# Four edge passes: sums taken group by group inside the TensorE turn, nine chunks instead of eight looked up on TensorE, and relation one-hots on ScalarE

**Profiler page.** One profiled execution on the slowest core, in us unless ns is written; L12 is line 12 of the kernel. 1 busy time (PEld: TensorE's weight loads), 2 busy tenths in 40 slices (PEclk: granted clock), 3 DMA queues, 4 the chain that ended last, 5 costly groups with the idle time before them and its releaser, 6 DMA issues. The chain is left out here.

```text
span 6296.3 us, 117277 instructions
## 1 busy us (share of the span) xinstructions
PE 4522.5 (72%) x27831; PEld 3245.9 (52%) x27832; DVE 4197.0 (67%) x7109; ACT 2868.7 (46%) x6167; POOL 3607.8 (57%) x2792
## 2 busy tenths in 40 slices
PE   1257775666657777776777657777777799999995
PEld 0246654545535555553666546665655555555552
DVE  5754443433347777775444367777777899999998
ACT  2345543444422222221555345555555555555553
POOL 1068873666646555552778677777777044444442
PEclk9998886777767777776888789999999899999997
DMA  2433332334332222222333233333333222222221
GB/s 93 164 70 76 77 72 63 93 90 93 91 79 64 63 64 64 64 64 52 74 75 75 69 55 64 65 65 64 65 65 64 60 65 67 66 66 66 67 66 28
DMA packets 389511, 448.14 MB, mean 71 GB/s; under 512 B 159350, under 2 KB 342778, under 8 KB 389345
## 3 DMA queue, kind: packets, MB, share of 16 engines
q1 hardware_dynamic: 308710, 424.52, 24.3%
q0 software_dynamic: 79200, 22.93, 5.6%
q10 hardware_dynamic: 1560, 0.18, 0.0%
HBM read 392.51 MB, written 52.05 MB: 71 GB/s over the span
## 5 line engine op out<-in xcount | busy, mean ns | idle before, releaser
L620 POOL DMA_INDIRECT work<-table,work x1155 | 1418.8, 1228 | 919.5 <-issue 549.1
L1589 PE MATMUL bank<-msplit,work 125*128 125x208 bf16 x7920 | 1012.9, 305 | 231.9 <-ACT work L701 188.2
L605 POOL DMA_INDIRECT ring<-table,stage x825 | 997.4, 1209 | 307.3 <-issue 304.8
L1589 PEld LDWEIGHTS bank<-msplit,work 125*128 125x128 bf16 x7920 | 899.6, 120 | 326.8 <-issue 165.7
L642 POOL DMA_INDIRECT wide<-x_table,wide x495 | 608.2, 1229 | 506.1 <-ACT wide L666 303.4
L666 ACT ACTIVATE wide<-wide 125x240 f32 (+2 forms) x715 | 319.2, 447 | 1048.0 <-DVE wide L1009 336.8
L1366 DVE TENSOR_TENSOR_SCAN work<-work,carry,bank 128x375 f32<-128x375 f32 x600 | 563.6, 982 | 249.6 <-issue 239.4
L1599 PE MATMUL bank<-wide 125*128 x2700 | 427.2, 200 | 389.5 <-issue 344.3
L662 POOL TENSOR_TENSOR work<-work 125x768 f32<-125x768 f32 x200 | 364.5, 1823 | 570.8 <-ACT work L874 570.8
L1599 PEld LDWEIGHTS bank<-wide 125*128 125x128 bf16 x2700 | 263.9, 98 | 573.3 <-issue 502.4
L1732 PE MATMUL bank<-work 125*125 125x512 f32 x1200 | 549.3, 594 | 0.0
(11 more groups left out here) (251 smaller groups left out, 8449.8 us busy)
## 6 DMA issues: line engine op xcount, KB each, us to landing
wide<-S_dram SPq DMA_DIRECT2D x240, 480.0 KB, 3.7
work<-pen_dram SPq DMA_DIRECT2D x300, 187.5 KB, 3.3
work<-key_dram SPq DMA_DIRECT2D x165, 250.0 KB
work<-in_dst_flat SPq DMA_DIRECT2D x200, 183.1 KB
work<-ef_parts SPq DMA_DIRECT2D x500, 72.5 KB
S_dram<-work SPq DMA_DIRECT2D x60, 480.0 KB, 2.5
wide<-rel_dram SPq DMA_DIRECT2D x55, 468.8 KB, 3.6
ef_parts<-wide SPq DMA_DIRECT2D x330, 58.6 KB
```

Source lines behind the costliest of these rows:

```text
L605: pool.indirect_dma_start(out=ring[:, k, 0:width], out_offset=None, in_=source, in_offset=bass.IndirectOffsetOnAxis(ap=stage[:, k:k + 1].b ...
L620: pool.indirect_dma_start(out=tring[par][:, NT + k, :], out_offset=None, in_=source, in_offset=bass.IndirectOffsetOnAxis(ap=tstage[par][:, ...
L1589: ins = mm(bank[:, j % 4, c * 256:c * 256 + UW], oh[par][:, m, (2 * j + c) * P:(2 * j + c) * P + 128], parts[:, q, m, :, :].rearrange("p f ...
```

**Old kernel.**

| what | before |
|---|---|
| median of the measured runs | 6292.53 us |
| profiled execution: time, span | 6298.17 us, 6296.3 us |
| PE, DVE, ACT, POOL busy | 72%, 67%, 46%, 57% of the span |
| stretch 360 to 980 us (l0a): PE, DVE, ACT, POOL busy; clock | 468.39, 273.43, 300.46, 456.52 us; 0.81 |
| stretch 980 to 1805 us (l0b) | 514.03, 321.32, 354.85, 479.12 us; 0.72 |
| stretch 1850 to 2930 us (l1) | 788.82, 817.23, 310.92, 603.66 us; 0.74 |
| stretch 2960 to 3590 us (l2) | 470.44, 302.62, 305.04, 470.90 us; 0.80 |
| one-hots on ScalarE, 1000 wide: Abs L697, Relu L701, mean of one | 1115 ns, 1120 ns |
| one-hots on ScalarE, 750 wide (L754, L758), mean of one, 2200 to 2600 us | 912 ns |
| relation one-hots on VectorE (L1068), mean of one, 2200 to 2600 us | 817 ns |
| six stores of feature parts (L470), one turn of l0b | 2.78 us |

**Reference program.**

```python
h = x @ W1                                                    # L0, twice
out = segment_sum(norm[:, None] * h[row], col)
...
h_src = h[src]                                                # L1
e = concat([h_src @ Ws.T, he @ Ws.T, h[dst] @ Ws.T], 1) @ Wa.T
msg = einsum('ei,eio->eo', h_src, W_rel[rel_type]) * e
h_out = segment_sum(msg, dst)
...
out = segment_sum(x[src] * edge_probs[:, None] * weight, dst) # L2
...
ex = exp(e2 - segment_max(e2, dst)[dst])                      # L3
ft = segment_sum(e1 * ex / segment_sum(ex, dst)[dst], dst)
```

**Patch.** A plain pass looks up 9 chunks on TensorE, in five sets of which the last holds one, and gathers 6. The fifth set shares bank 0 with the first, so that the first look-up of a turn waits for the last product of the turn before, and VectorE makes that product after the second rest. The sums of block b are taken during turn b + 3, one group after each look-up (l1: after the weight sets 1 to 5), instead of all together after turn b + 2; each group loads its own places. On the SyncE queue of the plain passes the load of the keys goes ahead of the load of the destination one-hots. The relation one-hots are made by two ScalarE activations (Abs, Relu), between the one-hots and the copy of the rows, instead of one VectorE comparison.

```diff
-NT = 8
+NT = 9
 ND = SLOTS_PER_TURN - NT
-SETS = NT // 2
+SETS = (NT + 1) // 2
...
                         features_in(it * 2 + (j + 2), j)
+                        key(it * 2 + (j + 5))
                         dst_onehots(it * 2 + (j + 2), j)
-                        key(it * 2 + (j + 5))
...
+                def relations(it, par, before):
+                    act.wait_ge(u_rrow, it * 16 + 16)
+                    if before:
+                        act.wait_ge(u_w, it * WSETS - WSETS)
+                    nc.scalar.activation(rel_oh[par][:, 0:SLOTS * P], rel_row[0:R, 0:SLOTS * P], ACT.Abs, scale=-1.0, bias=pcol[0:R, :]).then_inc(u_rabs, 1)
+                    act.wait_ge(u_rabs, it + 1)
+                    nc.scalar.activation(rel_oh[par][:, 0:SLOTS * P], rel_oh[par][:, 0:SLOTS * P], ACT.Relu, scale=-1.0, bias=one_col[0:R, :]).then_inc(u_roh, 1)
+
...
                     if rows:
+                        relations(it, par, not (first or second))
                         act.wait_ge(u_dma[par], half * (16 * ND1) + 16 * ND1)
...
                 def mult(it, par, j):
+                    n_of = min(2, NT - 2 * j)
                     q = it * SETS + (sets + j)
                     dve.wait_ge(t_te, q + 1)
                     dve.wait_ge(t_red, q + 1)
                     if j == 0:
                         dve.wait_ge(t_mask, it + (turns + 1))
-                    source = bank[0:P, j % 4, :].rearrange("p (g w) -> p g w", g=2)[:, :, 0:UW].rearrange("p g (f t) -> p g f t", f=F)
-                    v.tensor_tensor(picked[j], source, mask[par][:, 2 * j:2 * j + 2, :].unsqueeze(2).to_broadcast([P, 2, F, TH]), ALU.mult).then_inc(t_pick, 1)
+                    source = bank[0:P, j % 4, 0:n_of * 256].rearrange("p (g w) -> p g w", g=n_of)[:, :, 0:UW].rearrange("p g (f t) -> p g f t", f=F)
+                    v.tensor_tensor(picked[j][:, 0:n_of], source, mask[par][:, 2 * j:2 * j + n_of, :].unsqueeze(2).to_broadcast([P, n_of, F, TH]), ALU.mult).then_inc(t_pick, 1)
 
                 def reduce(it, par, j):
                     dve.wait_ge(t_pick, it * SETS + (sets + j + 1 + SETS))
-                    ins = v.tensor_reduce(tring[par][:, 2 * j:2 * j + 2, :], picked[j], X, ALU.add)
+                    n_of = min(2, NT - 2 * j)
+                    ins = v.tensor_reduce(tring[par][:, 2 * j:2 * j + n_of, :], picked[j][:, 0:n_of], X, ALU.add)
                     ins.then_inc(t_red, 1)
 
                 def high(it):
...
                         feature_rest(it - 1, 1 - par, False)
+                    mult(it, par, 4)
                     reduce(it, par, 3)
+                    reduce(it, par, 4)
...
-                def relations(it, par, before=True):
-                    dve.wait_ge(u_rrow, it * 16 + 16)
-                    if before:
-                        dve.wait_ge(u_w, it * WSETS - WSETS)
-                    v.tensor_scalar(rel_oh[par][:, 0:SLOTS * P], rel_row[0:R, 0:SLOTS * P], pcol[0:R, :], None, ALU.is_equal).then_inc(u_roh, 1)
...
-                        if n == 2 and look:
-                            relations(it, par, not first)
...
+                def sum_group(b, slot, turns_in, landings, j):
+                    row, at = ring_of(PE, b * PARTS + j, 1)[0], slots_of(PE, b * PARTS + j, 1)[0]
+                    if j == 0:
+                        pe.wait_ge(u_Sin[slot], landings + 16)
+                        pe.wait_ge(u_lo, turns_in + 2)
+                    for k in range(G):
+                        ins = mm(acc1[:, ds(at, AW1)], Sb1[slot][0:P, j * G + k, :],
+                                 V1[:, ds(row + k, 1), :, :].rearrange("p c q f -> p (c q f)"), start=False, stop=False, skip_group_check=True)
+                    if j == PARTS - 1:
+                        ins.then_inc(u_sum, 1)
+
                 def sum_block(b, slot, turns_in, landings):
-                    pe.wait_ge(u_Sin[slot], landings + 16)
-                    pe.wait_ge(u_lo, turns_in + 2)
-                    rows, at = ring_of(PE, b * PARTS, PARTS), slots_of(PE, b * PARTS, PARTS)
                     for j in range(PARTS):
-                        for k in range(G):
-                            ins = mm(acc1[:, ds(at[j], AW1)], Sb1[slot][0:P, j * G + k, :],
-                                     V1[:, ds(rows[j] + k, 1), :, :].rearrange("p c q f -> p (c q f)"), start=False, stop=False, skip_group_check=True)
-                    ins.then_inc(u_sum, 1)
+                        sum_group(b, slot, turns_in, landings, j)
...
-                def turn(it, par, look=True, weigh=True):
+                def turn(it, par, *summed, look=True, weigh=True):
                     for j in range(WSETS):
                         if j % 2 == 0 and j // 2 < SETS1 and look:
                             look_up(it, par, j // 2)
                         if weigh:
                             weights(it - 1, 1 - par, j)
+                        if summed and 1 <= j <= PARTS:
+                            sum_group(*summed, j - 1)
 
...
-                sum_block(0, 0, 0, 0)
                 with pe.Fori(0, (TURNS - 3) // 2) as it:
                     for j in range(2):
-                        turn(it * 2 + (j + 3), 1 - j)
-                        sum_block(it * 2 + (j + 1), 1 - j, it * 2 + (j + 1), it * 16 + 16 * j)
-                turn(TURNS, 1, look=False)
+                        turn(it * 2 + (j + 3), 1 - j, it * 2 + j, j, it * 2 + j, it * 16)
+                turn(TURNS, 1, TURNS - 3, 0, TURNS - 3, 8 * (TURNS - 3), look=False)
...
-                    pe.wait_ge(t_pick, it * SETS + (sets + j + 1))
-                    for c in range(2):
+                    freed = {0: 0, 4: 1}.get(j, j + 1 - SETS)
+                    pe.wait_ge(t_pick, it * SETS + (sets + freed + SETS))
+                    for c in range(min(2, NT - 2 * j)):
...
+                def sum_group(b, slot, turns_in, landings, j):
+                    group, tile = groups_of(PE, b * PARTS + j, 1)[0], tiles_of(PE, b * PARTS + j, 1)[0]
+                    if j == 0:
+                        pe.wait_ge(t_Sin[slot], landings + 8 * blocks + 16)
+                        pe.wait_ge(t_lo, turns_in + (turns + 2))
+                    for k in range(G):
+                        ins = mm(acc[:, ds(tile * AW, 3 * F)], Sb[slot][0:P, j * G + k, :],
+                                 V[:, ds(group * G + k, 1), :, :].rearrange("p c q f -> p (c q f)"), start=False, stop=False, skip_group_check=True)
+                    if j == PARTS - 1:
+                        ins.then_inc(t_sum, 1)
+
                 def sum_block(b, slot, turns_in, landings):
-                    pe.wait_ge(t_Sin[slot], landings + 8 * blocks + 16)
-                    pe.wait_ge(t_lo, turns_in + (turns + 2))
-                    groups, tiles = groups_of(PE, b * PARTS, PARTS), tiles_of(PE, b * PARTS, PARTS)
                     for j in range(PARTS):
-                        for k in range(G):
-                            ins = mm(acc[:, ds(tiles[j] * AW, 3 * F)], Sb[slot][0:P, j * G + k, :],
-                                     V[:, ds(groups[j] * G + k, 1), :, :].rearrange("p c q f -> p (c q f)"), start=False, stop=False, skip_group_check=True)
-                    ins.then_inc(t_sum, 1)
-
-                def turn(it, par):
+                        sum_group(b, slot, turns_in, landings, j)
+
+                def turn(it, par, *summed):
                     for j in range(SETS):
                         look_up(it, par, j)
+                        if summed:
+                            sum_group(*summed, j)
...
-                sum_block(0, 0, 0, 0)
                 with pe.Fori(0, (TURNS - 3) // 2) as it:
                     for j in range(2):
-                        turn(it * 2 + (j + 3), 1 - j)
-                        sum_block(it * 2 + (j + 1), 1 - j, it * 2 + (j + 1), it * 16 + 16 * j)
+                        turn(it * 2 + (j + 3), 1 - j, it * 2 + j, j, it * 2 + j, it * 16)
+                sum_block(TURNS - 3, 0, TURNS - 3, 8 * (TURNS - 3))
```

More of the change, by code:

```diff
@@ L64 @@
 assert TURNS % 2 == 1 and PIECE * TURNS == C * F and TURNS % RING == 5 and SLOTS * (RING // 2) >= T * G
-assert SLOTS == SLOTS_PER_TURN and NT % 2 == 0 and SETS == 4 and HALVES * TH >= T and BLOCKS % 4 == 0
+assert SLOTS == SLOTS_PER_TURN and SETS == PARTS and HALVES * TH >= T and BLOCKS % 4 == 0
 assert STEPS % 2 == 0 and STEPS % B_SLOTS == 0 and T % PER_BANK == 0 and (TURNS - 1) * PARTS % 2 == 0
@@ L348, in build @@
         f_in, f_out = [sem(f"f_in{i}") for i in range(2)], [sem(f"f_out{i}") for i in range(2)]
-        u_row, u_rrow, u_oh, u_abs, u_roh, u_mask = (sem(f"u_{x}") for x in ("row", "rrow", "oh", "abs", "roh", "mask"))
+        u_row, u_rrow, u_oh, u_abs, u_rabs, u_roh, u_mask = (sem(f"u_{x}") for x in ("row", "rrow", "oh", "abs", "rabs", "roh", "mask"))
         u_te, u_pick, u_red, u_w, u_prod, u_msum = (sem(f"u_{x}") for x in ("te", "pick", "red", "w", "prod", "msum"))
@@ L1117, in rest2, with turn @@
```

(6 more changed lines are left out.)

**Outcome.** Run time went down by 3.2%.

The changed kernel took 6089.76 us (median of four runs, 6088.23 to 6090.17) beside 6293.71 us for the kernel before on the same chip, a ratio of 0.9676 with a 95% interval of 0.9659 to 0.9692. The profiled execution has a span of 6088.3 us; the one before had 6296.3 us.

A forecast was written before the change was run, and what follows sets the result against it. GpSimd was to bound l0a and l2 with TensorE close behind, a SyncE-ScalarE loop l0b, and alternating VectorE and TensorE l1. Minus 110, plus 70 and minus 117 us made minus 157 us: 6135 us, range 6050 to 6250 us.

The forecast's parts named there:

- the charge for the sums in the turn: l1: sums fill TensorE's gaps inside the turn, though not for nothing; l1 was to gain 2.2 us of 19.1 us a turn.
- VectorE gains 0.8 us a turn from losing the relation comparison: l1: VectorE loses 0.8 us of relation one-hots a turn, and ScalarE has idle time for its 3.6 us.
- a bound by GpSimd: l0a and l2: GpSimd's gathers set the pace; seven need 10.6 us, the whole turn, and six need 9.1 us.
- TensorE was to be the next limit: l0a and l2: 54 look-ups (6.8 us), sums and a waiting first look-up hold the turn at 9.5 to 10 us.
- larger one-hots: l0b: Abs and Relu grow from 1000 to 1125 columns, 0.1 us each, 0.4 to 0.5 us in four.
- the S load standing ahead of the feature stores: l0b: behind the keys, the S load's 0.6 us of queue no longer hides in the wait but precedes the stores.
- The strongest way to a slower kernel: l0a, l2, l1: register loads five times a turn each stall TensorE by much of 1.77 us; kernel about 6330 us.

**Why the time fell, and which steps of the prediction held.**

Predicted were 6135 us, as -110 us in l0a and l2 together, +70 us in l0b and -117 us in l1. Measured were 6089.8 us, with -132, +107 and -202 us from the first to the last load of destination one-hots (S) of each pass, and some 20 us more between and behind the passes. The direction of every pass was right; the sizes in l1 and l0b were well off. That the sum came within 45 us is partly luck: the gain of l1 was 85 us too small, the loss of l0b 37 us too small, and the 20 us between the passes were not in the sum.

**The main cause: the sums left the boundary between two turns of l1.** With the sums as one block, TensorE loaded ten registers (2.3 us idle) and summed (2.75 us) between two turns, and VectorE waited 3.36 us for the next look-up. One group after each of five weight sets removed that wait (4.8 us in 26 turns), and l1 went from 1114.2 to 911.9 us. With the block put back alone the kernel took 6259.2 us, 169 us more than the changed kernel's 6089.8 us, where the whole change gave 204 us. From the first to the last S load l1 took:

| l1 | sums in one block | sums inside the turn |
|---|---|---|
| relation comparison on VectorE | 1114.2 us | 910.5 us |
| two activations on ScalarE instead | 1085.6 us | 911.9 us |

The upper row differs in l1 by the sums alone, and gives all of the gain. VectorE sets the pace of this pass (with the comparison on it and the sums inside the turn it is busy 807.8 of the 910.5 us): before, it waited for TensorE 64.1 us for look-ups and 8.9 us for products with the weights in 400 us, 3.6 us of each turn of 19.6 us. With the sums inside the turn and the comparison still on VectorE no such wait is left in 400 us, and the turn takes 15.7 us.

Predicted was 2.2 us a turn; 202.3 us in the 53 turns that it counted are 3.8 us. The mis-sized term was the charge for the sums in the turn: a wait of 3.36 us and a comparison of 0.8 us, less the 2.2 us forecast, leave about 2 us for them, and they cost VectorE nothing that shows. They stood in gaps in which TensorE waited for VectorE anyway, at 0.3 to 0.5 us a group: TensorE's waits for VectorE's products fell from 50.3 us in some 20 turns to 13.6 us in 26. The granted clock rose from 0.73 to 0.81.

**The step that failed: VectorE gains 0.8 us a turn from losing the relation comparison, and ScalarE has idle time for it.** ScalarE had idle time in sum, but not at that place. The two activations stand ahead of its copies, and VectorE waits for those (1.3 us a turn); TensorE waits for the relation one-hots (1.6 us a turn). With the comparison back on VectorE the kernel took 6084.4 us, no slower than the changed one. While the block of sums still stood, the same move was worth 28.6 us in l1.

**l0a and l2: right as a bound by GpSimd, too slow by 0.6 us a turn.** Seven gathers of 1.51 us made the turn before, six make it now. Predicted were 9.7 us because TensorE was to be the next limit; in the middle of l0a and l2 the turn is 9.11 and 9.17 us (means of 40 turns, as all middle turns here), and GpSimd still issues without a stop. The term that was mis-sized is TensorE's: 6.8 us of look-ups and 2.64 us of sums were to need 9.4 us, and from 400 to 850 us TensorE is busy 386.3 of 450 us, 7.8 us a turn, at a granted clock of 0.94 where it had 0.83 before. The forecast's own sum was also loose: 10.6 - 9.7 us is 0.9 us a turn and -99 us, not -110 us. What the prediction did not say is that two parts of the change need each other. From the first to the last S load l0a took:

| l0a | sums in one block | sums inside the turn |
|---|---|---|
| 8 chunks on TensorE | 616.7 us | 621.8 us |
| 9 chunks on TensorE | 622.3 us | 551.3 us |

The kernel of 616.7 us had the old queue order, the other three the new one; whether l0a and l2 need the new order was not tried. Each part alone gives nothing: with eight chunks GpSimd holds the turn at 10.6 us, with nine and a block TensorE holds it at 10.7 us.

**l0b: the right mechanism, 37 us too small.** The prediction had 0.5 us for larger one-hots and 0.6 us for the S load standing ahead of the feature stores in the SyncE queue, or slightly more, +70 us in all; measured were 107 us. The first to last S load of l0b with nine chunks:

| l0b | sums in one block | sums inside the turn |
|---|---|---|
| S load first, then keys | 819.8 us | 862.5 us |
| keys first, then S load | 897.5 us | 906.3 us |

Against 799.0 us before, nine chunks cost 20.8 us, near the forecast (0.4 us a turn over the pass, 0.25 us in its middle, where 14.13 us became 14.38 us). The mis-sized term is the place of the S load. It alone cost 77.7 us with the sums in one block; in the middle of the pass the turn went to 15.97 us, 1.6 us more instead of 0.6 us. Taking the sums inside the turn as well left the middle turn as it was (15.92 us) and added 8.8 us outside it. Where the 1.6 us go can be read from the means of some 40 turns: the time from ScalarE's last one-hot to the first of the six feature stores grew from 1.14 to 1.87 us, and the six stores took 3.53 us instead of 2.65 us. The load of the next features was not in use later after its issue (5.24 us beside 5.32 us). So half of the cost was the S load's own place in the queue, as forecast, and the other half, left out of the forecast, was slower stores behind it. And the queue order was not the only way there: with the old order the S load waits for sums that now end a turn later, and it falls just before the stores again (862.5 us, a middle turn of 15.0 us).

The Trainium skill, "DMA: Bandwidth & Descriptors", section "Queues, rings and completion order", says that the DMAs of SyncE share one row of rings, and that each DMA engine consumes its ring in order. By that the features could arrive later behind the 480 KB S load; their time from issue to use did not grow here (5.24 us beside 5.32 us). The stores slowed at their issue, and why they did stays open.

**The strongest way to a slower kernel was that register loads, five times a turn, would stall TensorE each time.** They did not: waits ahead of the sums fell from 51.8 us in 28 turns to 19.6 us in 33 turns of l0a. Ten registers at once, behind 54 queued look-ups, left TensorE idle for 34.1 us in 28 turns, 1.2 us a turn; two at a time cost 0.6 us a turn in all, most of it ahead of the last group, behind the short fifth look-up. The Trainium skill, "TensorE: Matmul & The Clock Gate", section "Specifications", gives TensorE a queue of 64 instructions, which fits with loads that hide behind queued matmuls; the depth itself is not shown by any run here.

**What to carry to other kernels.**

Work that stands between two turns costs whatever another engine waits for it: of the block's 5.0 us on TensorE, register loads included, VectorE waited 3.4 us in each turn of l1. Cut it into pieces and put them where its engine waits anyway. When two engines have nearly equal turns, as GpSimd and TensorE in l0a, relieving one shows nothing until the other is relieved too, so test the two by themselves and together. Before a transfer is moved in a queue, or its trigger is made later, ask in each pass what stands behind it: here the new order and the later sums, each by itself, put a 480 KB load ahead of the stores that set the pace of l0b. The order alone cost 1.6 us a turn, the later sums alone 0.6 us, and both together no more than the order.

**What the runs showed of the hardware that I had not expected.**

- The granted clock changed in l1 at the same work. It was 0.73 before, when TensorE waited some 5.2 us a turn and at most 2.6 us at a time; 0.81 with the sums inside the turn (2.6 us a turn, at most 2.5 us); and 0.86 with the relation one-hots on VectorE as well (2.8 us a turn, at most 1.8 us). That it follows the length of the waits is a reading of these three, not shown. In l0a it was 0.91 instead of 0.82. Twelve look-up matmuls took 2.26 us where the granted clock was 0.50 (1.2 GHz; 1210.3 to 1215 us) and 1.24 us where it was 1.00 (2.4 GHz; 650 to 655 us). In l0b, after an idle stretch of 6.25 us, two sets in a row took 2.26 us; in l0a, with waits of 0.7 to 0.9 us, most took 1.25 us, but not all: after a wait of 0.85 us one set took 2.26 us.
- ScalarE's activations grow almost linearly with their width: 912 ns for 750 columns, 1115 to 1120 ns for 1000, 1222 to 1226 ns for 1125 and 1.85 us for 1875.
- The six feature stores of 58.6 KB in the SyncE queue took 2.6 to 3.0 us (mean 2.7 us) when only the keys went ahead of them, 2.8 to 4.1 us (mean 3.5 us) right behind the 480 KB S load, and 3.0 us in the mean with the keys between the S load and them.
